# Attention layer on a graph: column steps, squares, masks and corrections in another order

### What does this kernel compute?

```python
h = relu(layernorm(x))                       # 4096 x 128
fun7 = proj(expmap0([0, logmap0(h)[:, 1:] @ W_gcn]))
h = logmap0(fun7) @ W_att
e = h @ a[:F] + (h @ a[F:]).T
att = softmax(where(adj > 0, e, MASK_FILL), axis=1)
emb = proj(elu(att @ h))
out = x + expmap0(sigmoid(logmap0(emb)))
```

### Which lines change?

The squares of groups 4, 5 and 6 go from VectorE to ScalarE, those of group 7 from ScalarE to VectorE. The column steps of the first batch lose their five empty steps and are placed more densely in the front; the reduction to `negD` stands ahead of `iq`. The masks of group 0 are made before the centring of group 7, and TensorE's `high_part(0)` stands before the probes of group 5. All corrections go by ScalarE and VectorE together, and they are placed behind later masks. ScalarE's `wsq` and TensorE's product with it move from the front to behind the first corrections; `need` becomes the first step of the guard.

```diff
-ALONE = (7,)
-DVE_SQUARES = (4, 5, 6)
+DVE_SQUARES = (7,)
@@ ScalarE
-            for g in range(GROUPS):
+            high(0)
+            squares(0)
+            for g in range(1, SPLIT):
                 high(g)
-                if g == SPLIT:
-                    roots(0)
...
+                keep_zT(g - 1)
+            roots(0)
+            high(4)
+            logarithms(0)
+            keep_zT(3)
+            squares(4)
+            high(5)
+            keep_zT(4)
+            weights_of(0)
+            squares(5)
+            high(6)
+            keep_zT(5)
+            high(7)
+            squares(6)
+            keep_zT(6)
             lengths(1)
             roots(1)
+            keep_zT(7)
+            logarithms(1)
             corrections(0)
-            logarithms(1)
-            corrections(1)
             weights_of(1)
-            corrections(2)
-            corrections(3)
+            for g in range(1, SPLIT):
+                corrections(g)
+            act.wait_ge(w_in, 16)
+            act.activation(wsq_junk[:, :], wg_s[:, 1:1 + PROBES], ACT.Square, accum_out=wsq[:, :]).then_inc(wsq_ready, 1)
             for b in range(2):
                 act.wait_ge(probed, PARTS[b + 1])
...
+            corrections(4)
             mean_row(0)
-            for g in range(SPLIT, GROUPS):
+            for g in range(SPLIT + 1, GROUPS):
                 corrections(g)
@@ VectorE, after statistics, centre and low of groups 0 to 3
+            run(statistics(4), first)
+            low(3)
+            some(first, 1)
+            run(centre(4), first)
+            run(statistics(5), first)
+            low(4)
+            some(first, 1)
+            run(centre(5), first)
+            run(statistics(6), first)
+            some(first, 1)
+            run(statistics(7), first)
+            low(5)
+            run(centre(6), first)
+            some(first, 1)
+            run(masks_of(0), first)
+            run(centre(7), islice(second, 2))
+            low(6)
+            some(second, 1)
+            low(7)
+            some(second, 1)
+            run(squares(7), islice(second, 2))
+            run(masks_of(1))
+            run(masks_of(2), second)
+            run(masks_of(3), second, second)
+            corrections(0)
             for _ in second:
                 pass
+            run(masks_of(4))
             corrections(1)
+            run(masks_of(5))
             corrections(2)
             corrections(3)
+            run(masks_of(6), checks)
+            corrections(4)
+            corrections(5)
+            run(masks_of(7), checks)
+            for _ in checks:
+                pass
+            corrections(6)
             corrections(7)
@@ TensorE, after probes(1)
+            transposes(3)
+            probes(2)
+            probes(3)
+            transposes(4)
+            maximum()
+            probes(4)
+            transposes(5)
             high_part(0)
+            pe.wait_ge(c_split, 1)
+            for n in range(SPLIT):
+                sum_of_all(n)
+            probes(5)
+            transposes(6)
+            transposes(7)
+            probes(6)
+            high_part(1)
+            probes(7)
+            high_part(2)
+            high_part(3)
+            low_part(0, 1)
+            pe.wait_ge(wsq_ready, 1)
+            pe.matmul(pWsq, ones[:, :], wsq[:, :], start=True, stop=True).then_inc(wsq_made, 1)
+            high_part(4)
+            low_part(1, 2)
             pe.wait_ge(c_split, 2)
             for n in range(SPLIT, GROUPS):
                 last = sum_of_all(n)
             last.then_inc(mean_made, 1)
             low_part(2, 3)
             high_part(5)
+            mean_products(0)
             low_part(3, 4)
+            high_part(6)
+            low_part(4, 5)
+            low_part(5, 6)
+            high_part(7)
             pe.wait_ge(bad_ready, 1)
             pe.matmul(pFlag, ones[:, :], bad[:, :], start=True, stop=True).then_inc(bad_made, 1)
+            low_part(6, 7)
+            last_low()
```

More of the change, by code:

```diff
@@ L5 @@
 from contextlib import ExitStack
+from itertools import islice
 CORES = 8
@@ L320, in corrections @@
             def corrections(g):
-                if g in ALONE:
-                    return
                 act.wait_ge(delta_ready, part(g) + 1)
@@ L484, in columns @@
                 yield
-                for _ in range(2 if b == 0 else 0):
-                    yield
                 dve.wait_ge(y_ready, b + 1)
@@ L503, in columns @@
                 chain.end()
-                for _ in range(3 if b == 0 else 0):
-                    yield
                 dve.wait_ge(lw_ready, b + 1)
@@ L531, in columns @@
                 yield
+                if b == 0:
+                    dve.wait_ge(max_made, 1)
+                    dve.tensor_reduce(negD[:, :], pMax, AX.X, ALU.max, negate=True).then_inc(d_ready, 1)
+                    yield
                 chain.end()
@@ L540, in columns @@
                 dve.tensor_tensor(zlo[:, q, 0], iq[:, q], zhi[:, q, 0], ALU.subtract).then_inc(iq_ready, 1)
[L541 to L545, removed]
                 yield
@@ L567, in corrections @@
             def corrections(g):
[L568 to L578, removed]
+                dve.wait_ge(scaled, g + 1)
+                dve.tensor_tensor(zlo2[:, group(g), :], zlo2[:, group(g), :], zlo[:, group(g), :],
+                                  ALU.add).then_inc(lo2_ready, 1)
             def guard():
                 chain = col_step
+                dve.wait_ge(wsq_made, 1)
+                chain.start(dve.tensor_scalar(need[:, :], pWsq, PROBE_REL, PROBE_ABS, ALU.mult, ALU.add))
+                yield
+                chain.end()
                 chain.start(dve.tensor_scalar(pb[:, :], s[:, :], need[:, 0:1], None, ALU.mult))
@@ L597, in guard, with run, some @@
                                          ALU.max).then_inc(bad_ready, 1)
[L599 to L604, removed]
+            def run(work, *between):
+                for _ in work:
+                    for of in between:
+                        next(of, None)
+            def some(of, steps):
+                for _ in range(steps):
+                    next(of, None)
@@ L605, in _, with masks_of @@
+            def masks_of(n):
+                for t in range(n * GT, (n + 1) * GT):
+                    masks(t)
+                    yield
+            first, second, checks = columns(0), columns(1), guard()
+            run(statistics(0))
+            run(centre(0))
+            for g in range(1, 4):
+                run(statistics(g))
                 if g == 3:
                     prepare()
[L607 to L636, removed]
+                low(g - 1)
+                run(centre(g))
+            prepare_vector()
+            run(statistics(4), first)
+            low(3)
+            some(first, 1)
@@ L637, in _ @@
+            run(squares(7), islice(second, 2))
[3 more added lines that the diff above has]
+            corrections(0)
             for _ in second:
                 pass
-            checks = guard()
-            corrections(0)
-            masks_of(4)
+            run(masks_of(4))
             corrections(1)
+            run(masks_of(5))
             corrections(2)
-            masks_of(5, checks)
             corrections(3)
-            corrections(7)
@@ L647, in _ @@
[L647 to L651, removed]
+            run(masks_of(6), checks)
[5 more added lines that the diff above has]
+            corrections(6)
+            corrections(7)
             def squares_of(to, of, t, out_):
@@ L816, in low_part, with last_low @@
                     neighbours(t, zlo2[:, t, :], mask[:, t, :], False, False)
[L818 to L821, removed]
+            def last_low():
+                pe.wait_ge(lo2_ready, GROUPS)
+                for t in range(TILES - GT, TILES):
                     last = neighbours(t, zlo2[:, t, :], mask[:, t, :], False, t == TILES - 1)
@@ L843, in _ @@
             probes(1)
[L844 to L856, removed]
-            high_part(0)
-            probes(GROUPS - 1)
-            for n in range(1, SPLIT):
-                high_part(n)
+            transposes(3)
[5 more added lines that the diff above has]
+            transposes(5)
+            high_part(0)
+            pe.wait_ge(c_split, 1)
[14 more added lines that the diff above has]
+            low_part(1, 2)
             pe.wait_ge(c_split, 2)
-            pe.wait_ge(iq_ready, 2)
             for n in range(SPLIT, GROUPS):
@@ L865, in _ @@
             last.then_inc(mean_made, 1)
[L866 to L869, removed]
             low_part(2, 3)
             high_part(5)
+            mean_products(0)
             low_part(3, 4)
-            low_part(4, 6)
+            high_part(6)
+            low_part(4, 5)
+            low_part(5, 6)
+            high_part(7)
             pe.wait_ge(bad_ready, 1)
             pe.matmul(pFlag, ones[:, :], bad[:, :], start=True, stop=True).then_inc(bad_made, 1)
```

(2 more changed lines are left out.)

### Where does the old version spend its time?

How to read it: one execution, slowest core, us unless ns; L and a number is a source line. 1 busy time by engine, 2 the same in 40 slices (tenths; PEclk the granted TensorE clock), 3 DMA queues, 4 the chain that set the end, 5 groups by cost and what they waited for, 6 DMA issues and landing times.

```text
span 67.2 us, 1062 instructions; the slowest of 8 cores (66.5 to 67.2 us)
## 1 busy us (share of the span) xinstructions
PE 34.7 (52%) x290; PEld 21.1 (31%) x290; DVE 48.6 (72%) x222; ACT 36.8 (55%) x124; POOL 11.6 (17%) x32
## 2 busy tenths in 40 slices
PE   0000756638071254969499899999997900000000
PEld 0000745436071242963143173434443700000000
DVE  0069998999987999985799999999702298334820
ACT  3406799999718053299985960991004332890100
POOL 4219950000000040000005000740000000606000
PEclk9999999999999999999999999999999965555555
DMA  0697999999999999999993000000000000000040
GB/s 0 218 292 141 306 324 162 179 190 168 176 173 180 171 151 173 161 190 163 173 166 63 0 0 10 0 5 0 0 0 0 0 0 0 0 10 0 10 145 16
DMA packets 2888, 6.92 MB, mean 103 GB/s; under 512 B 320, under 2 KB 832, under 8 KB 2880
## 3 DMA queue, kind: packets, MB, share of 16 engines
q0 software_dynamic: 1152, 4.19, 38.4%
q1 hardware_dynamic: 1584, 2.49, 13.2%
q10 hardware_dynamic: 144, 0.13, 0.6%
HBM read 10.75 MB, written 0.26 MB: 164 GB/s over the span
## 4 chain that ended last, share of the span: by engine, by line
DVE 52%; PE 13%; ACT 13%; issue 9%; DMA 5%; POOL 3%; POOLq 1%; DVEq 0%; ACTq 0%
DVE sb_arena L564 9%; DVE sb_z L421 7%; PE bank L798 6%; DVE sb_arena L440 5%; DVE sb_pairs L415 5%; DMA sb_xs<-x 5%; ACT sb_zT L291 4%; ACT sb_arena L297 3%; DVE sb_zpairs L428 3%; ACT sb_arena L285 3%; DVE sb_zlo L577 2%; DVE sb_zlo L572 2%; PE bank L887 2%; DVE sb_e L673 2%; POOL sb_invl L258 2%
## 5 line engine op out<-in xcount | busy, mean ns | idle before, releaser
L784 PE MATMUL bank<-sb_id,sb_arena 128*128 128x128 f16 x64 | 8.3, 310 | 14.6 <-DVE sb_arena L440 14.6
L798 PE MATMUL bank<-sb_arena 128*128 128x512 f16 x32 | 11.5, 466 | 1.3 <-DVE sb_arena L564 1.3
L784 PEld LDWEIGHTS bank<-sb_id,sb_arena 128*128 128x128 f16 x64 | 6.2, 140 | 15.4 <-DVE sb_arena L440 8.2
L285 ACT ACTIVATE sb_arena<-sb_z 128x512 f16<-128x512 f32 x8 | 5.0, 627 | 10.3 <-DVE sb_z L421 10.3
L564 DVE TENSOR_SCALAR sb_arena<-sb_raw,sb_whi 128x512 f16<-128x512 bf16 x32 | 10.1, 341 | 0.0
L415 DVE BATCH_NORM_STATS2 sb_pairs<-sb_xs 128x6 f32<-128x256 f32 x16 | 6.2, 420 | 3.9 <-DMA sb_xs<-x 3.9
L326 ACT ACTIVATE sb_zlo<-sb_arena,sb_delta 128x128 f16<-128x128 f16 x28 | 8.6, 386 | 0.0
L798 PE MATMUL bank<-sb_arena,sb_zlo 128*128 128x512 f16 x32 | 8.3, 379 | 0.0
L291 ACT ACTIVATE sb_zT<-bank 128x1024 f16<-128x1024 f16 x8 | 8.0, 1004 | 0.0
L421 DVE TENSOR_SCALAR sb_z<-sb_xs,sb_pairs 128x128 f32<-128x128 f32 x32 | 8.0, 285 | 0.0
L440 DVE TENSOR_TENSOR sb_arena<-sb_z,sb_arena 128x512 f16<-128x512 f32 x8 | 5.4, 673 | 0.7 <-ACT sb_arena L285 0.6
(11 more groups left out here) (132 smaller groups left out, 61.3 us busy)
## 6 DMA issues: line engine op xcount, KB each, us to landing
sb_raw<-adj POOLq DMA_DIRECT2D x8, 512.0 KB, 19.1
sb_xs<-x SPq DMA_DIRECT2D x7, 256.0 KB, 6.2
sb_w_all<-weights SPq DMA_DIRECT2D x1, 257.0 KB, 5.5
out<-sb_res SPq DMA_DIRECT2D x2, 128.0 KB, 2.3
sb_xs<-x ACTq DMA_DIRECT2D x1, 128.0 KB, 3.5
sb_xs<-x SPq DMA_DIRECT2D x1, 128.0 KB, 3.2
```

The costliest lines, as they stand in the source:

```text
L285: act.activation(zhi[:, group(g), :], z[:, group(g), :], ACT.Copy).then_inc(zhi_ready, 1)
L784: last = pe.transpose(pZT[g % 2][:, n * P:(n + 1) * P], split[:, g * GT + k, half, :], id16[:, :])
L798: return pe.matmul(pAgg[:, :], features, edges, start=start, stop=stop)
```

### How long did it take before?

| what | value |
|---|---|
| median of the runs | 69.05 us |
| the profiled execution's own time | 68.98 us |
| its span on the slowest core (core 6) | 67.2 us |
| spans of the eight cores | 66.5 to 67.2 us |
| busy VectorE, ScalarE, TensorE | 48.6, 36.8, 34.7 us |
| last aggregation product ends, first epilogue read starts | 51.1, 51.15 us |
| granted TensorE clock, 10 to 54 us and 58 to 67 us | 1.00 and 0.50 |
| `wsq` on ScalarE (L351, with its read of the accumulator) | 16.04 to 16.35 us |
| its product (L849), the mean's (L827), the flag's (L875), on TensorE | 0.57, 0.38, 0.41 us |

### Did it help?

The kernel now needs 3.1% less time.

The changed kernel took 67.41 us (median of four runs, 66.62 to 67.96) against 69.0 us for the kernel before; the ratio is 0.9689 with an interval of 0.9646 to 0.9731. Timed again on another chip it took 67.09 us, ratio 0.9778 (0.9726 to 0.983). The forecast was 68.9 us. Each median is of all four runs; the ratios go by the two runs of each four (66.62 and 66.99 us, then 67.09 and 67.67 us) in which the two dies of the chip were alike.

What follows compares the result with a forecast made beforehand. TensorE's last run was taken to bound the kernel: wsq wait to 39.3 us, then 9.5, 0.94 and 0.8 us to 50.6, plus 0.3: 50.9 against 51.1 us, about 0.2 us gain; predicted 68.9 us, range 67.9 to 70.0 us.

Steps and rivals of the forecast that it cites:

- TensorE's last run sets the end: End of the aggregation: TensorE's nearly gapless run of large products, until 51.1 us before, sets it; only what moves it counts.
- late masks and corrections: Last group, end of the sums: 0.3 us added because three correction groups now follow the mean row.
- A new wait, some 2 us, for wsq behind three groups of corrections: TensorE after the first four low products: idles some 2 us, since ScalarE makes wsq behind 3.60 us of corrections.
- First mask near 23.5 us: End of the front: the first mask comes near 23.5 instead of 30.26 us.
- The second batch's exponent only near 34.5 us: Second batch: exponent at 36.04 us before, only near 34.5 us now, since its steps are spread over the masks.
- the move of the squares: VectorE loses the squares of groups 4 to 6, gains group 7's: two sets fewer save 2.2 us.
- the other side: Slower case: column steps wait on ScalarE, exponent at 35.5 us, wsq carries 1 us to the end, 69.9 us; chance of slower 0.31.
- TensorE's products behind the wait at 0.216 us: Aggregation after the wsq wait: large products run almost without a gap, 0.216 us apart; 44 products take 9.5 us.

### Why was the prediction wrong?

The main cause of the measured gain, 69.0 to 67.41 us, is that the squares of three groups left VectorE, which sets the pace of the front, for ScalarE, which had idle time there, while VectorE took those of one group. Moved alone, in the kernel before, they brought 69.05 to 66.96 us; with them put back into the changed kernel it took 71.98 us, slower than the kernel before. What hides most of the rest is the new wait for `wsq` (a scalar that ScalarE makes for the guard) and the fall of TensorE's clock behind it: with `wsq` in the front the changed kernel took 64.5 us.

- **TensorE's last run sets the end.** Right. From the product with `wsq` to the read of the sums it took 11.3 us on a core at full clock (36.16 to 47.45 us); the forecast had 11.3 us and 0.3 us more for late masks and corrections, which didn't come.
- **A new wait, some 2 us, for wsq behind three groups of corrections.** Right in place and length: 2.05 us. ScalarE's three groups took 3.60 us, as forecast. For `wsq` itself and its way to TensorE the forecast put 0.4 and 0.5 us; from the end of the corrections to the product it took 0.26 us. From the exponent to the product with `wsq` it was 4.07 us where the forecast had 4.8 us.
- **First mask near 23.5 us.** Right in size: 22.97 us.
- **The second batch's exponent only near 34.5 us.** This is the step that failed. It came at 32.09 us on core 0 and at 31.65 to 33.22 us over the cores. The forecast allowed 11 us from the first mask to it; 9.1 us were taken. A mask alone takes 0.28 us, with one column step behind it 0.35 us and with two about 0.57 us (starts 29.23, 29.58, 29.93 and 30.82, 31.38 us), so the steps spread over the masks cost little. The forecast also saw the move of the squares as 2.2 us of VectorE time and didn't follow it to the exponent. Moved alone it brought the exponent from 35.39 to 36.04 us forward to 33.28 to 34.23 us. The new order added about 1.4 us more (means over the cores 33.65 and 32.24 us), but only with the squares gone: with the squares back in the new order the exponent was again at 35.65 to 36.18 us. So the parts don't add: 2.1 us (squares alone) and 0.75 us (order alone, with `wsq` in the front) against 4.55 us together (squares and order, with `wsq` in the front). The traces show why, by VectorE's waits ahead of that exponent, alike on all cores. The kernel before stood 0.70 us for the product with `wsq` and 1.06 us for ScalarE's `y`; the squares moved alone left 1.54 and 0.76 us; the new order with the old squares left 1.50 us for `y`; both together left neither. The forecast had only said that the first of these leaves the front and gave none of them a length. The 2.4 us that the exponent came earlier than forecast went straight through `wsq` to the end, by the very path that the forecast named for the other side.
- **TensorE's products behind the wait at 0.216 us.** Right on a part of the cores, wrong on the others. The forecast left the granted clock out. After the wait it fell to 0.50 on four of eight cores (1, 2, 4 and 5), and four products took 1.71 instead of 0.86 us; those cores took 64.5 to 66.0 us where cores 0, 6 and 7 took 62.9 to 63.2 us, and the slowest core is the time. The slowest, core 4, had also waited 1.40 us for the last group of `x` in the front, a wait that the forecast didn't have either. With the wait filled with products that nothing uses no core fell and the time was 66.26 us. The price of the fall is clear on a core: from the exponent to the read of the sums the three cores 1, 2 and 5 took 16.7 us and core 4 16.8 us, the cores that kept the clock 15.4 us. In the time of the kernel it is less certain, about 0.8 to 1.2 us (67.09 and 67.41 us against 66.26 us; the runs come from different chips, and the intervals of the ratios, 0.9541 to 0.9645 and 0.9646 to 0.9731, only just part). The wait itself costs 1.6 us on a core even at full clock (15.4 us on that way with the wait, idle or filled, against 13.8 us with `wsq` in the front), and 1.8 us by the times (66.26 against 64.5 us).

The misses have opposite signs. On core 0 the sums ended at 47.4 us where the forecast had 50.9 us: 2.4 us by the exponent, 0.7 us by the shorter way from it to the product with `wsq`, 0.3 us by the late masks that didn't come. On core 4, which gives the time, the late input took back 1.1 us of that and the clock 1.4 us, so that its sums ended at 50.0 us. That the forecast of 68.9 us is only 1.5 us off is thus in part luck: the forecast had named neither the late input nor the clock, which took part of the miss back.

The Trainium skill, page "Perfetto Trace Analysis", section "Matmul Optimizations", says that the matmul engine scales its power with utilization and that products should run back to back in batches; the traces agree, since 2.05 us of idle time were enough to lose the full level on some cores. The Trainium skill, page "TensorE: Matmul & The Clock Gate", section "What's actually happening", says that the monitor of activity runs freely and isn't restarted with a kernel. No run here shows the monitor; that the cores that fell were 1, 2, 4 and 5 in one execution and 0, 3, 5 and 6 in another would fit it.

Left open: what dense steps, early masks and the order of the corrections are worth each; they were only tried together. Read from the trace, the way from VectorE's step with `y` to the exponent is 2.95 us in the new order and 3.75 us in the old, with either place of the squares. Also read from the trace, the order shortens the way from the exponent to the read of the sums from 15.11 to 13.79 us when `wsq` is early; part of that is that more products are done before the exponent.

### What carries over to other kernels?

Follow work that leaves the pacing engine to the last step that the consumer waits for, and price interleaved small steps by the starts in the trace, not by adding their durations. When a change reorders the queue of an engine, list for each wait what its producer has ahead of it in its own queue: here a scalar that only a late guard needs stood behind three groups of corrections on ScalarE and ahead of the main products on TensorE, and cost 1.6 us even on a core that kept its clock. A wait on TensorE can have a second price, the clock of the products behind it, and it must be read on every core, not on one. Check the printed clock against the distance of the products' starts: here 1.00 stood in the view while they were 0.426 us apart.

### What did the runs show of the hardware?

An idle stretch of 2.05 us on TensorE inside a run of 128x512 products at the full level was followed, 0.4 to 1.4 us after its end, by some 3.4 us at a granted clock of 0.50 on four of eight cores in each of two profiled executions of the changed kernel; the other four kept 1.00 through the same stretch. Which cores it hits changes from execution to execution. The fall comes there after the work has resumed, so that the timeline shows slow products and not the idle time as its place.

With the squares put back into the changed kernel, four of the five cores with an idle stretch of 2.04 to 2.07 us fell, between 0.4 us before its end and 0.4 us after it; on core 2 the low level lasted 6.8 us, on the others 3.4 us. The three cores that stood only 0.67 to 1.11 us kept 1.00. With the squares put back and `wsq` in the front, four cores had an idle stretch of 1.68 or 1.69 us for the transposed tiles (0, 1, 3 and 5), and two of them (1 and 3) fell at its end. With the stretch of 2.05 us filled by eight products no core fell. Why one core falls and another with the same idle time does not, no run here shows.

Ahead of the dense products TensorE was at the lower level in every kernel, whatever the view of the clock prints: the 128x512 products started 0.426 us apart on the cores of the kernel before until 35.2 to 38.3 us, and those of the changed kernel that came ahead of 26.9 to 32.2 us stood the same 0.426 us apart; at the full level it is 0.216 us. The rise, too, came at different times on different cores of one execution: in the kernel before they lie 3.0 us apart.
